# Depthwise convolutions of k, v and half of q on 32x32 tiles of TensorE's array, their column groups added by a product

## The edit

k's two halves, v's two halves and q's second half (five half convolutions) run on TensorE as 32x32 tiles. For each tap t, three products with a 32x32 diagonal act on the three groups of 32 channels, and put their sums in column group t % 4 and in one bank for each channel group. ScalarE copies the 128 x 864 partial sums to SBUF, and three products with four stacked 32x32 identities add up the four column groups (`fold`). The bias is added when that is read out: by ScalarE for k's first half and both of v's, by VectorE for the other two. VectorE keeps the eight taps of q's first half alone. GpSimd makes 27 diagonals of 96x32 in place of 18 of 96x96. On ScalarE the fill of `xn_lo`'s last row falls away, and the rounding of `w2` to `w2_hi` moves from ahead of k's read-out to between the read-outs of v's two halves. The q, k, v projections use more banks.

```diff
-QKV_BANKS = (0, 1, 2, 6, 7)
-QK_TURNS = {Q: (1, 2), K: (0, 5)}
+QKV_BANKS = (0, 1, 2, 6, 7) * 2 + (0, 1, 3, 5, 6)
+QK_TURNS = {Q: (2, 6), K: (0, 1)}
+GRP = 32
+CONVS = ((K, 0), (K, 1), (Q, 1), (V, 0), (V, 1))
+CONV_BANKS = (0, 5, 0, 0, 5)
+FOLD_BANKS = (3, 3, 3, 3, 1)
...
-        diag = sb("diag", [C, 18 * C])
+        diag = sb("diag", [C, 27 * GRP])
+        parts = sb("parts", [128, 2 * 3 * HP])
...
+        def conv_parts(m):
+            at = CONV_BANKS[m] * BANK
+            return psum[:, at:at + 3 * BANK].rearrange("p (i n) -> p i n", n=BANK)[:, :, 0:HP]
+
+        def parts_of(m):
+            return parts[:, m % 2 * 3 * HP:(m % 2 + 1) * 3 * HP].rearrange("p (i n) -> p i n", n=HP)
...
-                pool.tensor_scalar(diag[:, i * C:(i + 1) * C], ident[0:C, 0:C], pars[0:C, w:w + 1], None,
-                                   ALU.mult).then_inc(diag_set, 1)
+                pool.tensor_scalar(diag[:, i * GRP:(i + 1) * GRP], cst[0:C, K_FOLD:K_FOLD + GRP], pars[0:C, w:w + 1],
+                                   None, ALU.mult).then_inc(diag_set, 1)
...
-                diagonal(9 + t, V, t)
+                diagonal(9 + t, Q, t)
+            for t in range(9):
+                diagonal(18 + t, V, t)
...
-            def k_evict():
-                act.wait_ge(kconv_done, 1)
-                act.activation(half(qkc, 0, PIX), bank(3, cols=HP), ACT.Identity,
-                               bias=conv_bias(K)).then_inc(k_ready, 1)
+            def copy_parts(m):
+                act.wait_ge(conv_done, m + 1)
+                if m >= 2:
+                    act.wait_ge(fold_done, m - 1)
+                act.activation(parts_of(m), conv_parts(m), ACT.Copy).then_inc(conv_copied, 1)
+
+            def folded(m, dst, done):
+                act.wait_ge(fold_done, m + 1)
+                act.activation(dst, bank(FOLD_BANKS[m], cols=HP), ACT.Identity, bias=conv_bias(CONVS[m][0])).then_inc(
+                    done, 1)
...
-            act.activation(grid(qkc[:, 0:PIX]), tap_all(Q, 0), ACT.Identity, scale=tap_weight(Q, 0),
+            act.activation(grid(half(qkc, 0)), tap(Q, 0, 0), ACT.Identity, scale=tap_weight(Q, 0),
                            bias=conv_bias(Q)).then_inc(q_first, 1)
             act.wait_ge(xn_left, 1)
             act.wait_ge(xn_right, 1)
             act.activation(xn_hi[C:C1, :], xn[C:C1, :], ACT.Copy).then_inc(hl_rows, 1)
-            act.activation(xn_lo[C:C1, :], xn[C:C1, :], ACT.Copy, scale=0.0).then_inc(hl_rows, 1)
-            act.wait_ge(w2_in, 16)
-            act.activation(w2_hi[:, :], w2s[:, :], ACT.Copy).then_inc(w_hi, 1)
-            k_evict()
+            copy_parts(0)
+            copy_parts(1)
+            folded(0, half(qkc, 0, PIX), fold_out)
             k_square(0)
-            act.wait_ge(pool_done, projected(V, NB - 1))
-            act.activation(grid(half(vc, 1)), tap(V, 0, 1), ACT.Identity, scale=tap_weight(V, 0),
-                           bias=conv_bias(V)).then_inc(v_first, 1)
+            copy_parts(2)
+            k_square(1)
+            act.wait_ge(k_squared, 2)
+            act.activation(norms[:, 1:2], ssq[:, 1:2], ACT.Sqrt, bias=ssq[:, 2:3]).then_inc(k_root, 1)
+            turn_copy(K, 0, 1)
+            turn_copy(K, 1, 2)
             act.wait_ge(q_tap, 8)
-            act.wait_ge(k_squared, 1)
+            act.wait_ge(fold_out, 3)
+            act.wait_ge(k_squared, 2)
             act.activation(sqj[:, :], qkc[:, 0:PIX], ACT.Square, accum_out=ssq[:, 0:1]).then_inc(q_squared, 1)
             act.wait_ge(q_squared, 1)
             act.activation(norms[:, 0:1], ssq[:, 0:1], ACT.Sqrt).then_inc(q_root, 1)
-            turn_copy(K, 0, 1)
-            turn_copy(Q, 0, 2)
-            turn_copy(Q, 1, 3)
-            k_square(1)
-            act.wait_ge(k_squared, 2)
-            act.activation(norms[:, 1:2], ssq[:, 1:2], ACT.Sqrt, bias=ssq[:, 2:3]).then_inc(k_root, 1)
             act.wait_ge(warmed, 1)
             act.activation(warm[:, :], pars[0:C, P_TEMP:P_TEMP + 1], ACT.Exp, scale=0.0).then_inc(warmed, 1)
             act.wait_ge(nmax_done, 1)
             act.activation(ex[:, :], sc[:, :], ACT.Exp, bias=nmax[:, 0:1]).then_inc(exp_done, 1)
+            copy_parts(3)
+            copy_parts(4)
+            folded(3, half(vc, 0), v_half)
             act.wait_ge(warmed, 2)
             act.activation(warm[:, :], ssq[:, 0:1], ACT.Gelu)
+            act.wait_ge(w2_in, 16)
+            act.activation(w2_hi[:, :], w2s[:, :], ACT.Copy).then_inc(w_hi, 1)
+            folded(4, half(vc, 1), v_half)
             act.wait_ge(go_one, 1)
 
             def attended(b, i, j):
                 act.wait_ge(av_done, b + 1)
-                act.activation(go[0:C, i:j], bank((0, 2, 1)[b], cols=j - i), ACT.Gelu).then_inc(go_done, 1)
-
-            def v_evict(i):
-                act.wait_ge(vconv_done, i + 1)
-                at, to = V_ROWS[i] * POOL, V_ROWS[i + 1] * POOL
-                act.activation(vc[:, at:to], bank((7, 6)[i], cols=to - at), ACT.Identity, bias=conv_bias(V)).then_inc(
-                    v_half, 1)
-
-            v_evict(0)
-            v_evict(1)
+                act.activation(go[0:C, i:j], bank((0, 3, 1)[b], cols=j - i), ACT.Gelu).then_inc(go_done, 1)
...
-            for n in range(1, projected(K, NB - 1)):
+            for n in range(1, len(QKV_ORDER)):
...
-                o = grid(qkc[:, 0:PIX])
-                dve.scalar_tensor_tensor(o, tap_all(Q, t), w, o, ALU.mult, ALU.add).then_inc(q_tap, 1)
-                if t <= 3:
-                    pool_block(11 + t)
-
-            def v_add_tap(t):
-                w = pars[0:C, P_DW + 9 * V + t:P_DW + 9 * V + t + 1]
-                if t == 1:
-                    dve.wait_ge(v_first, 1)
-                    dve.wait_ge(pool_done, projected(V, NB - 1))
-                else:
-                    dve.wait_ge(v_tap, t - 1)
-                o = grid(half(vc, 1))
-                dve.scalar_tensor_tensor(o, tap(V, t, 1), w, o, ALU.mult, ALU.add).then_inc(v_tap, 1)
-
-            for t in range(1, V_EARLY):
-                v_add_tap(t)
+                o = grid(half(qkc, 0))
+                dve.scalar_tensor_tensor(o, tap(Q, t, 0), w, o, ALU.mult, ALU.add).then_inc(q_tap, 1)
+
+            def folded(m, dst):
+                g = CONVS[m][0]
+                dve.wait_ge(fold_done, m + 1)
+                dve.tensor_scalar(dst, bank(FOLD_BANKS[m], cols=HP), pars[0:C, P_BDW + g:P_BDW + g + 1], None,
+                                  ALU.add).then_inc(fold_out, 1)
+
+            def turn_copy(b, at):
+                dve.wait_ge(qkt_done, at)
+                dve.tensor_copy(half(qkt, b), bank(QK_TURNS[Q][b], cols=HP)).then_inc(q_turned, 1)
+
+            folded(1, half(qkc, 1, PIX))
+            folded(2, half(qkc, 1))
+            dve.wait_ge(k_root, 1)
+            need(mark(dve.tensor_scalar(floored[:, 1:2], norms[:, 1:2], NORM_FLOOR, None, ALU.max)))
+            dve.reciprocal(rn[:, 1:2], floored[:, 1:2]).then_inc(rk_done, 1)
+            turn_copy(0, 3)
+            turn_copy(1, 4)
...
-            v_add_tap(V_EARLY)
-            dve.wait_ge(kconv_done, 2)
-            dve.tensor_scalar(half(qkc, 1, PIX), bank(5, cols=HP), pars[0:C, P_BDW + K:P_BDW + K + 1], None,
-                              ALU.add).then_inc(k_ready, 1)
-            dve.wait_ge(qkt_done, 4)
-            dve.tensor_copy(half(qkt, 1, PIX), bank(QK_TURNS[K][1], cols=HP)).then_inc(k_turned, 1)
-            dve.wait_ge(k_root, 1)
-            need(mark(dve.tensor_scalar(floored[:, 1:2], norms[:, 1:2], NORM_FLOOR, None, ALU.max)))
-            dve.reciprocal(rn[:, 1:2], floored[:, 1:2]).then_inc(rk_done, 1)
             blk = cst[0:C, K_BLK:K_BLK + C]
             dve.wait_ge(cst_in, 16)
             need(n)
             dve.wait_ge(spread_done, 1)
-            need(mark(dve.scalar_tensor_tensor(rblk[:, :], bank(0, cols=C), rqt[:, 0:1], blk, ALU.mult, ALU.mult)))
+            dve.scalar_tensor_tensor(rblk[:, :], bank(5, cols=C), rqt[:, 0:1], blk, ALU.mult, ALU.mult).then_inc(
+                rows_scaled, 1)
...
-            v_add_tap(V_EARLY + 1)
             dve.wait_ge(att_turned, 1)
-            dve.tensor_tensor(att_t[:, :], bank(3, cols=C, at=128), blk, ALU.mult).then_inc(att_copied, 1)
-            for t in range(V_EARLY + 2, 9):
-                v_add_tap(t)
...
-                return pe.matmul(o, w_h, m_l, start=False, stop=stop)
+                return pe.matmul(o, w_h[0:rows], m_l[0:rows], start=False, stop=stop)
...
-            def k_convolve(b, a, z):
-                if a == 0 and b == 0:
-                    pe.wait_ge(xn_ready, NB)
-                    pe.wait_ge(pool_done, projected(K, 2))
-                elif a == 0:
-                    pe.wait_ge(pool_done, projected(K, NB - 1))
-                for t in range(a, z):
-                    pe.wait_ge(diag_set, t + 1)
-                    ins = pe.matmul(bank((3, 5)[b], cols=HP), diag[:, t * C:(t + 1) * C], tap(K, t, b),
```

(132 more changed lines are left out.)

## What the kernel has to compute

```python
qkv = einsum('bchw,oc->bohw', layernorm_c(x), w_qkv) + b_qkv   # 3*96 channels, 48x48
qkv = max over 2x2 pixels                                      # 24x24 = 576 pixels
qkv = conv_general_dilated(qkv, w_dw, (1, 1), 'SAME', feature_group_count=3*c) + b_dw  # depthwise 3x3
q, k, v = split(qkv)                                           # 8 heads of 12 channels
q, k = q / norm(q), k / norm(k)
attn = einsum('bhcn,bhdn->bhcd', q, k) * temperature           # 12x12 per head
out = sum over 4 cuts of topk_softmax(attn, cut) @ v * a
x = x + einsum(w_proj, repeat2x2(gelu(out))) + b_proj
t = tokens of x
gates = top 2 of 4 of softmax(layernorm(t) @ gate_w + gate_b), scaled to sum 1
x = t + sum over experts of gate * (gelu(layernorm(t) @ w1 + b1) @ w2 + b2)
```

## Where the time went without the edit

| what | value |
| --- | --- |
| time, median of 3 runs | 131.36 us (131.06 to 131.53) |
| the profiled execution | 131.59 us, span 129.5 us |
| TensorE (PE) busy | 123.8 us, 96% of the span |
| VectorE (DVE) busy | 108.6 us, 84% |
| ScalarE (ACT) busy | 82.3 us, 64% |
| GpSimd (POOL) busy | 31.3 us, 24% |
| chain that ended last, by engine | PE 90%, DVE 5%, ACT 2% |
| granted TensorE clock | 0.9 or more of full speed in every slice |

### Profiler output for the unedited kernel

The page is one execution under the profiler, slowest core; times in us unless marked ns, Lnnn a source line. Parts: engine busy times, 40 slices in busy tenths (PEclk is TensorE's granted clock), DMA queues, the critical chain, the costliest instruction groups (busy, mean ns, idle before and its releaser), DMA issues.

```text
span 129.5 us, 1950 instructions
## 1 busy us (share of the span) xinstructions
PE 123.8 (96%) x648; PEld 91.4 (71%) x648; DVE 108.6 (84%) x284; ACT 82.3 (64%) x127; POOL 31.3 (24%) x50
## 2 busy tenths in 40 slices
PE   6999999999999999999999999999999999999980
PEld 2335744667997786566887878877778877889950
DVE  5779879999599989999778599999977959696992
ACT  1535769955764157399696777755777577767810
POOL 8669449992009200370000000000000000000000
PEclk9999999999999999999999999999999999999999
DMA  4999900000000000000266999004000010001001
GB/s 115 282 265 218 198 5 0 0 0 0 5 3 0 0 0 3 0 0 0 53 192 178 244 254 235 0 0 117 2 0 0 0 57 0 5 0 57 3 0 57
DMA packets 4233, 8.24 MB, mean 64 GB/s; under 512 B 1950, under 2 KB 3310, under 8 KB 4128
## 3 DMA queue, kind: packets, MB, share of 16 engines
q1 hardware_dynamic: 3822, 7.68, 23.6%
q10 hardware_dynamic: 402, 0.45, 1.3%
HBM read 7.17 MB, written 0.96 MB: 63 GB/s over the span
## 4 chain that ended last, share of the span: by engine, by line
PE 90%; DVE 5%; ACT 2%; issue 1%; DVEq 0%
PE psum L965 17%; PE psum L969 17%; PE psum L966 17%; PE psum L1019 9%; PE psum L997 7%; PE psum L1187 5%; PE psum L1009 3%; PE psum L953 3%; PE psum L985 2%; PE psum L961 2%; PE psum L978 2%; PE psum L1117 2%; DVE qkc L897 1%; DVE vc L726 1%; DVE xs L907 1%
## 5 line engine op out<-in xcount | busy, mean ns | idle before, releaser
L879 DVE TENSOR_TENSOR h_lo<-hf,h_hi 128x960 fp32r<-128x960 f32 (+1 forms) x25 | 27.8, 1116 | 9.3 <-ACT hf L532 8.3
L531 ACT ACTIVATE h_hi<-psum 128x960 fp32r<-128x960 f32 (+1 forms) x25 | 23.5, 940 | 17.0 <-PE psum L969 17.0
L532 ACT ACTIVATE hf<-psum 128x960 f32<-128x960 f32 (+1 forms) x29 | 27.2, 937 | 2.0 <-PE psum L969 2.0
L965 PE MATMUL psum<-xn_hi,w_hi 97*128 97x480 f32 (+1 forms) x60 | 23.6, 394 | 0.0
L969 PE MATMUL psum<-xn_lo,w_hi 97*128 97x480 f32 (+1 forms) x60 | 22.4, 373 | 0.0
L966 PE MATMUL psum<-xn_hi,w_lo 97*128 97x480 f32 (+1 forms) x60 | 22.3, 372 | 0.0
L965 PE MATMUL psum<-h_hi,w_hi 128*96 128x480 f32 (+1 forms) x52 | 19.4, 373 | 0.1
L966 PE MATMUL psum<-h_hi,w_lo 128*96 128x480 f32 (+1 forms) x52 | 19.2, 369 | 0.0
L969 PE MATMUL psum<-h_lo,w_hi 128*96 128x480 f32 (+1 forms) x52 | 19.2, 368 | 0.0
L965 PEld LDWEIGHTS psum<-xn_hi,w_hi 97*128 97x128 f32 x60 | 11.3, 188 | 2.6 <-issue 0.5
L1019 PE MATMUL psum<-xn,pars 97*96 97x480 f32 (+1 forms) x30 | 12.6, 555 | 0.3 <-ACT xn L408 0.3
(11 more groups left out here) (160 smaller groups left out, 186.3 us busy)
## 6 DMA issues: line engine op xcount, KB each, us to landing
gb<-gates SPq DMA_DIRECT2D x4, 720.0 KB, 6.2
xs<-x SPq DMA_DIRECT2D x1, 900.0 KB, 7.3
out<-xs SPq DMA_DIRECT2D x5, 180.0 KB, 2.0
xn<-gates SPq DMA_DIRECT2D x1, 720.0 KB, 12.2
w1s<-w SPq DMA_DIRECT2D x1, 576.0 KB
w2s<-w SPq DMA_DIRECT2D x1, 576.0 KB, 10.5
xte<-xt SPq DMA_DIRECT2D x2, 270.0 KB, 5.4
xte<-xt SPq DMA_DIRECT2D x2, 180.0 KB, 3.1
```

What stands on the lines that cost most here:

```text
L531: act.activation(pair_of(h_hi, n), src, ACT.Gelu)
L532: act.activation(pair_of(hf, n), src, ACT.Gelu).then_inc(gelu_done, 1)
L879: dve.tensor_tensor(pair_of(h_lo, n), pair_of(hf, n), pair_of(h_hi, n).bitcast(F32), ALU.subtract).then_inc(h_split, 1)
L965: pe.matmul(o, w_h, m_h, start=start, stop=False)
```

## Measured

Change in run time: +2.4%.

The changed kernel took 134.72 us in the median of four runs (134.12 to 139.21), the kernel before 131.22 us (131.06 to 131.53). The ratio is 1.0243, with a 95% interval from 1.0195 to 1.0292: slower, clear of noise, though whether by more than 2% is open.

The account below looks back on a forecast made before the run. The prediction took the first Gelu's start as decisive, with one long dependence before it and TensorE full after: 4.1 us later, less perhaps 0.3 us from VectorE, on 131.22 us gave 135.2 us, between 132.9 and 137.2.

Parts of the forecast that it names:

- the 4.1 us: Ahead of the expert products: first Gelu near 44.0 us instead of 39.93, 4.1 us later, moving everything behind it.
- the price of a tile product: TensorE's half convolutions: 0.038 us per record, 54 records, so 2.1 us and some 0.6 us of drain.
- the early stage: Up to the product of the scores: that product at 35.0 to 36.0 us against 35.43, so no gain.
- The strongest counter-case of the forecast: Convolutions to first Gelu: 1.4 us a half, cheapest folds, v's tail hidden; about 130.0 us; faster by over 0.3%: chance 0.11.
- ScalarE's row behind v's convolutions: Before the first Gelu: last copy, first read-out, table load and dummy, w2 rounding, second read-out in series, 4.5 us.

## Looking back

### Why the time was as forecast and the reason was not

The forecast was 135.2 us, slower, and 134.72 us was measured. The time and the direction came out. The mechanism did not: the 4.1 us were to come from ScalarE delaying the first Gelu, and they came from TensorE's clock. The Gelu started 3.8 us before its forecast time, and the clock cost 3.3 to 3.5 us that were not in the forecast: two errors of about the same size cancelled, and that the time came out is luck.

**The main cause of the slowdown.** ScalarE now rounds w2 (1.15 us) between the two read-outs of v, while TensorE waits with nothing to do for 1.23 us. Then, 0.5 us behind that pause in one profiled execution and 1.8 us behind it in another, the chip grants half the clock (0.50, 1.2 of 2.4 GHz), for 17 us in the one and 3.4 us in the other, in a stretch where TensorE is fully busy. With seven more idle products (products whose result nobody uses) in the pause and nothing else changed, the kernel took 131.27 us, level with the kernel before (ratio 0.9988), at a mean clock of 0.993 or more. With a pause of 1.28 us put into the kernel before, whose convolutions are the old ones, the clock fell as well, and it took 136.24 us; with one of 0.47 us it kept its clock and took 132.08 us. That the new products on 32x32 tiles bring the fall is ruled out by this, and by a run with all of them and a pause of 0.40 us, at a mean clock of 0.997 or more. Whether they lengthen it was not tested. Nor is such a pause the only way into a low clock: one of 19 further executions of the kernel before took 137.43 us at a mean clock of 0.944. No trace of it was kept, and its cause is open.

**The step that failed first: the price of a tile product.** The forecast took 0.038 us for each record of TensorE from the start-up products on tiles, so 2.1 us for a half convolution of 54 records, and 0.6 us of drain. In the kernel after, 108 records took 3.11 us; less the last one's 0.40 us that is 2.71 us over 107 steps, 0.025 us each, and a half costs 1.4 us. The start-up rows were taken while TensorE was slow. Its first seven idle products took 3.17 us in all, and seven of the same kind at 38.52 us, in the run with the pause filled, took 1.67 us. One tile product lasted 682 ns at the start and 400 ns in the convolutions. From the kernel before, at the start, and from the kernel after, in the convolutions (the last gives ns min/median/max, then the first and last start):

```profile
1.19 3.17 PE L953 MATMUL psum<-idle_b 128*128 128x512 bf16 x7 [1.19 <-DVE idle_b L656]
```

```profile
L1008 PE MATMUL psum<-pooled,diag x270: 397/400/428, 22.8 to 35.6; 32*32 32x288 f32 x135
```

At the start the durations were longer by a factor of 1.9 and 1.7, and the steps by 1.5, near what half the clock would give. The profile prints a granted clock of 1.00 for that start too, so only the durations tell, and the half clock there is inferred from them. The Trainium skill, on the page "TensorE: Matmul & The Clock Gate" (section "Wait — 56ns, not 53.3ns?"), gives about 25 ns as the least from one start to the next for small matmuls. The trace agrees: 25.3 ns a step, here for tile products of 288 columns.

**What that did to the early stage.** The forecast said that the product of the scores would stand at 35.0 to 36.0 us, no gain. It stood at 33.05 us against 35.43 before: each of the three halves ahead of it was 0.7 us cheaper, 2.1 us in all, and drained in 0.4 us. v's two halves then started at 32.9 us and not near 35, took 3.12 us and not 4.2 and a drain, and ended at 35.99 us and not near 39.5. That is 3.5 of the 3.8 us by which the Gelu came ahead of its forecast time. The strongest counter-case of the forecast named this, faster tiles with folds at their cheapest (0.69 us measured), but put the time at about 130 us. The faster tiles and the cheap folds happened, the gain did not.

**What held.** ScalarE's row behind v's convolutions was right in content and size. From its last copy (36.04 us) to the first Gelu (40.17 us) it took 4.13 us, where 4.5 us were forecast. From the product of the scores to the first Gelu it was 7.12 us against 4.50 before. This took back the 2.4 us of the faster softmax, so the Gelu started 0.24 us later, not 4.1. The Trainium skill says in "TensorEngine Tiling (Array Packing)", section "PSUM Bottleneck", that tiling speeds up TensorE but not the emptying of PSUM, which can become the limit. The trace agrees in part. Emptying one half of v took a copy of 0.89 us, a fold of 0.69 us and a read-out of 0.49 us, more than the 1.4 us of its tile products. But the copies were not the limit yet, as ScalarE waited 0.57 us for TensorE ahead of the last one.

**What was never asked.** The forecast moved everything behind the first Gelu by the Gelu's own delay. It did not ask what a wait of 1.23 us does to the speed of the products behind it. The kernel before has one idle product at this place, and TensorE does not wait behind it; the change kept that one product, which takes 0.38 us, for a gap of about 1.6 us. In the kernel before:

```profile
40.02 0.38 PE L953 MATMUL psum<-idle_b 128*128 128x512 bf16 x1
...
40.25 0.45 PE L1103 MATMUL psum<-pars,go 97*120 97x100 f32 x2
```

**How much each part is worth.** With the rounding of w2 ahead of the first copy of partial sums, where ScalarE waits 1.86 us anyway, the changed kernel took 129.61 us, 1.2% below the kernel before. Between 134.72 us and that lie 5.1 us, for a move of 1.15 us. The run with the pause filled divides them: 3.45 us are the clock (134.72 to 131.27), and 1.66 us are the later rounding itself. Without the execution of 139.21 us and the three near 133.0 us of the run with the pause filled, the medians are 134.3 and 131.0 us, and the parts 3.3 and 1.4 us. Of the second part the Gelu's start explains 1.0 us (39.61 to 38.59 us); where the rest lies is not shown. With the rounding early the change is a gain, which the placement of one copy turned into a loss.

### What to carry to other kernels

A copy that is moved to another place in its engine's program must be priced twice: by its own length, and by the pause that it makes on TensorE, if TensorE is the limit behind it. Where such a pause cannot be avoided, cheap products in it that write to a free bank can keep the clock. Here they saved 3.3 to 3.5 us, and the product behind the Gelu started 0.1 us later for them (0.42 us behind the Gelu's start, against 0.30). Take the price of a product from a stretch in which TensorE ran at full speed, and check that by a product of known shape beside it.

### What was unexpected of the hardware

- Pauses of 0.99, 1.23 (in two executions) and 1.28 us near 40 us were each followed by a fall of the granted clock to 0.50, pauses of 0.40 and 0.47 us by none. The fall began 0.15 to 2.5 us behind the end of the pause, with TensorE busy meanwhile. Full work in the 2 us from 36 to 38 us did not prevent it. More on when it falls was not measured.
- The fall lasted 3.4, 7, 10 or 17 us in the traces of four executions, with TensorE fully busy in it. The executions of the changed kernel lay between 132.21 and 139.21 us accordingly, while eight idle products in place of one brought ten of them to between 130.86 and 133.01 us. What sets the length of the fall stays open, and so do the 133.0 us of three of those ten, at mean clocks of 0.995 and 0.996.
- At the start of the kernel the profile prints a granted clock of 1.00 while products take 1.7 to 1.9 times as long as later.
